# Attention inner step: another order of TensorE's work, and the zeros of the value table written by other engines

### What does this kernel compute?

```python
qkv = layernorm(x) @ qkv_w.T + qkv_b          # 2048 x 384
q, k = rope(q), rope(k)                       # 16 heads of 8
attn = softmax(einsum('bhnd,bhmd->bhnm', q, k) * 8 ** -0.5)   # 16 x 2048 x 2048
x = x + einsum('bhnm,bhmd->bhnd', attn, v) @ proj_w.T + proj_b
...
x = x + sigmoid(xr @ W_r.T) * (square(relu(xk @ W_k.T)) @ W_v.T)
x = x + linear_attention(layernorm(x))
x = x + sigmoid(xr @ W_r.T) * (square(relu(xk @ W_k.T)) @ W_v.T)
```

### What was edited?

In a step, TensorE's order goes from "first max pair, scores 0 and 1, sums, second max pair, scores 2 and 3" to "scores 0 and 1, second max pair, score 2, sums, the next step's first max pair, score 3". One first max pair is therefore issued ahead of the loop. The zeros of the value table, which GpSimd wrote in three fills after the layernorm, are written by VectorE (one half of the tiles) and ScalarE (the other half) as their first instructions; GpSimd's fill with ones and ScalarE's copy of the values wait for both. The orders of ScalarE and VectorE within a step stay as they are.

```diff
@@ gpsimd
             sides = vt[:, :, :, :].rearrange("p t (a b h) s -> p (t a) b h s", a=2, b=2)
-            pool.memset(sides[:, :, 0, :, D:], 0.0)
-            pool.memset(sides[:, :, 1, :, 0:16], 0.0)
-            link(pool.memset(sides[:, :, 1, :, 16 + D:], 0.0))
+            pool.wait_ge(zeros_s, 2)
             for b in range(2):
                 pool.memset(sides[:, :, b, :, 16 * b + D:16 * b + D + 1], 1.0)
@@ scalar, store_qv
                 act.wait_ge(qv_mm, 2 * i + 2)
+                act.wait_ge(zeros_s, 2)
@@ scalar, start
+            act.memzero(vt[:, NT // 2:, :, :]).then_inc(zeros_s, 1)
             apply_norm(0)
@@ tensor
             def step(n, kt):
                 g = n * STEPS + kt
                 ahead = g + LEAD
+                scores(n, kt, (0, 1))
                 if ahead < UNITS * STEPS:
-                    if ahead % STEPS == 0:
-                        pe.wait_ge(queries_s[ahead // STEPS % 2], turned_by(ahead // STEPS, 1))
-                    max_scores(ahead, 0)
-                scores(n, kt, (0, 1))
+                    max_scores(ahead, 1)
+                scores(n, kt, (2,))
                 if g >= LAG:
                     sums(g - LAG)
-                if ahead < UNITS * STEPS:
-                    max_scores(ahead, 1)
-                scores(n, kt, (2, 3))
+                if ahead + 1 < UNITS * STEPS:
+                    u = (ahead + 1) // STEPS
+                    if (ahead + 1) % STEPS == 0:
+                        pe.wait_ge(queries_s[u % 2], turned_by(u, 1))
+                    max_scores(ahead + 1, 0)
+                scores(n, kt, (3,))
                 for key in beside(n, kt):
                     do_beside(key)
@@ tensor, ahead of the loop
+            max_scores(LEAD, 0)
             pe.wait_ge(values_s, CHUNKS)
@@ vector, start
+            dve.memset(vt[:, 0:NT // 2, :, :], 0.0).then_inc(zeros_s, 1)
             dve.wait_ge(k_s, 16)
             dve.tensor_copy(identb[:, :], ident).then_inc(identb_s, 1)
```

More of the change, by code:

```diff
@@ L225, in build @@
         values_s = sem("values_ready")
+        zeros_s = sem("value_zeros_ready")
         q0t_s = sem("first_queries_turned")
```

### What does the profiler show before the change?

The page is one execution under the profiler, slowest core; times in us unless marked ns, Lnnn a source line. Parts: engine busy times, 40 slices in busy tenths (PEclk is TensorE's granted clock), DMA queues, the critical chain, the costliest instruction groups (busy, mean ns, idle before and its releaser), DMA issues.

```text
span 837.5 us, 12401 instructions
## 1 busy us (share of the span) xinstructions
PE 713.2 (85%) x4800; PEld 223.1 (27%) x4800; DVE 716.7 (86%) x866; ACT 603.9 (72%) x1158; POOL 102.2 (12%) x145
## 2 busy tenths in 40 slices
PE   3575899999999998999899989998999998898775
PEld 3442122222222222222222222222222222342654
DVE  5998999999999999999999999999999999670676
ACT  4453577787778877877788778777887787876034
POOL 7499600000000000000000000000000000220222
PEclk9786799999999999999999999999999999999999
DMA  3000000000000010001000101010101000000001
GB/s 110 14 2 6 20 10 16 11 16 10 17 10 16 7 20 7 20 7 20 7 20 4 23 4 23 4 23 4 23 2 26 1 14 1 13 2 0 1 1 50
DMA packets 40425, 12.26 MB, mean 15 GB/s; under 512 B 35888, under 2 KB 40112, under 8 KB 40368
## 3 DMA queue, kind: packets, MB, share of 16 engines
q1 hardware_dynamic: 40368, 11.49, 6.1%
HBM read 2.29 MB, written 1.05 MB: 4 GB/s over the span
## 4 chain that ended last, share of the span: by engine, by line
PE 58%; DVE 19%; ACT 17%; issue 3%; POOL 1%; DMA 1%; SPq 0%; DVEq 0%; ACTq 0%
PE ps L732 26%; PE ps L778 16%; ACT kn_raw L551 14%; DVE mpart L1093 11%; PE ps L720 10%; PE ps L805 2%; PE ps L660 1%; DVE stats L1008 1%; DMA x<-x_dram 1%; POOL rstd L342 1%; ACT kn_raw L540 1%; PE ps L670 1%; DVE kn_raw L1069 1%; DVE qn_raw L1107 1%; ACT xn L454 1%
## 5 line engine op out<-in xcount | busy, mean ns | idle before, releaser
L1093 DVE TENSOR_REDUCE mpart<-ps 128x2 f32<-128x1024 f32 x512 | 600.0, 1219 | 56.2 <-PE ps L720 55.6
L551 ACT ACTIVATE kn_raw<-ps 128x512 f32<-128x512 f32 x1024 | 531.9, 603 | 145.3 <-PE ps L778 144.9
L778 PE MATMUL ps<-qb,kb 64*128 64x512 bf16 x1024 | 281.3, 381 | 50.6 <-ACT kn_raw L551 48.9
L732 PE MATMUL ps<-kn_raw,vt 128*32 128x512 f32 x2048 | 273.0, 605 | 0.2 <-ACT kn_raw L551 0.2
L720 PE MATMUL ps<-kb,qa 64*128 64x512 bf16 x1024 | 202.2, 393 | 24.6 <-DVE mpart L1093 23.6
L778 PEld LDWEIGHTS ps<-qb,kb 64*128 64x128 bf16 x1024 | 73.0, 94 | 199.3 <-ACT kn_raw L551 176.8
L720 PEld LDWEIGHTS ps<-kb,qa 64*128 64x128 bf16 x1024 | 49.4, 93 | 281.8 <-issue 165.8
L341 POOL TENSOR_SCALAR ve<-mv 128x4 f32<-128x4 f32 x16 | 4.8, 302 | 681.5 <-DVE mv L1011 681.0
L732 PEld LDWEIGHTS ps<-kn_raw,vt 128*32 128x32 f32 x2048 | 40.3, 108 | 59.2 <-issue 57.2
L644 PE MATMUL ps<-kc,xn 128*128 128x128 f32 x64 | 10.4, 290 | 18.0 <-ACT xn L454 14.1
L485 ACT ACTIVATE kb<-ps 128x1024 bf16<-128x1024 bf16 x16 | 15.8, 1023 | 10.6 <-PE ps L670 10.6
(11 more groups left out here) (119 smaller groups left out, 331.3 us busy)
## 6 DMA issues: line engine op xcount, KB each, us to landing
x<-x_dram SPq DMA_DIRECT2D x4, 256.0 KB, 5.3
qb<-qn_raw SPq DMA_TRANSPOSE x64, 2.4
out_dram<-x SPq DMA_DIRECT2D x4, 256.0 KB, 2.3
qa<-qn_raw SPq DMA_TRANSPOSE x60, 2.4
w<-w_dram SPq DMA_DIRECT2D x1, 641.0 KB, 6.8
w<-w_dram SPq DMA_DIRECT2D x1, 384.0 KB, 4.7
kc<-k_dram SPq DMA_DIRECT2D x1, 192.0 KB, 2.9
```

The lines of the kernel that those rows point to most:

```text
L551: act.activation(probs[:, j % PROBS, :], ps[:, bank(key), :], ACT.Exp, scale=SCALE).then_inc(ring_used, 1)
L732: last = pe.matmul(ps[32 * h:32 * h + 32, B_OUT, :], vt[:, kt, HQ * (n % QUADS) + h, :], probs[:, j % PROBS, :], start=(kt == 0 and n % 2 ...
L778: pe.matmul(ps[:, bank(key), :], kb[rows, 2 * (n % QUADS) + h // 2, kt * P:(kt + 1) * P], qb[rows, n % 2, h // 2, :], start=True, stop=Tru ...
L1093: dve.tensor_reduce(mpart[:, n % 2, t, 2 * pr:2 * pr + 2, j], ps[:, B_PAIR + 2 * pr:B_PAIR + 2 * pr + 2, :], AX.X, ALU.max).then_inc(pair_ ...
```

### What were the times without the change?

| what | value |
| --- | --- |
| time, median of 3 runs (lowest, highest) | 837.79 us (836.82, 839.16) |
| profiled execution: its own time, its span | 839.44 us, 837.5 us |
| busy share of the span: PE, DVE, ACT, POOL | 85%, 86%, 72%, 12% |
| 130 to 720 us: busy PE, DVE, ACT of 590.00 us | 535.08, 536.02, 473.98 us |
| starts of the sums in three steps that follow one another | 401.81, 404.41, 407.02 us |
| one max reduction of a pair (512 of them) | 1219 ns, 600.0 us busy in all |
| one exponential of a score (1024 of them) | 603 ns, 531.9 us busy in all |
| GpSimd's three zero fills of `vt` (L404, L405, L406) | from 16.60 to 21.91 us, 2.66, 1.81 and 0.96 us each |
| first x in SBUF, first work of ScalarE on it | 7.38 us, 10.75 us |

### What did the forecast say?

The prediction took a loop through TensorE and ScalarE, not VectorE, to bound the steps. Start -3.7, copies +3.6 and last steps about +1 summed to +0.9 us, no real change: 838.7 us, range 834.3 to 842.3.

### Did it help?

New time over old: 1.0075, so slower.

The changed kernel takes 844.06 us (median of 4 runs, 842.57 to 845.71), beside 837.65 us for the kernel before (836.82 to 839.16): ratio 1.0075, 95% interval 1.0047 to 1.0103. It is slower, by about 6.4 us, and lies above the forecast range. The profiled execution took 842.85 us with a span of 840.9 us.

The account below looks back on a forecast made before the run.

Parts of the forecast that it names:

- the same loop of 2.60 us: Plain steps: the loop through TensorE and ScalarE only turns, so a step stays at 2.60 us.
- ScalarE's copy of the sums costs about 0.5 us seven times: Copy steps: copy and third exponential both delay the fourth, about 0.5 us, seven times, +3.6 us.
- 0 to 2 us in the last twenty steps: Last twenty steps: ScalarE's extra jobs have three exponentials instead of two before the loop closes, another 0 to 2 us.
- The same pieces follow each other: Steps: exponential, score, sums, max pair and score keep their sequence in the new order, so the same 2.60 us.
- The early zeros gain 3.7 us: Start: VectorE's first key cast falls from 4.16 to 0.43 us, the early fills falling into waits for x: -3.7 us.
- The way that the forecast named for the other side: Loop: a single score, not a pair, ahead of the sums' max pair takes 0.02 us off each step: 834.0 us.

### Why was the prediction wrong?

Forecast were 838.7 us, no real change, with a range up to 842.3 us; measured were 844.06 us, 0.75% slower. The main cause is the new order of TensorE's work. Run alone, with the zeros left as they were, it took 846.17 us beside 837.09 us, a loss of 9.1 us; the early zeros alone gained 1.8 us (835.26 us). The forecast had 3.6 us of this loss, from ScalarE's copies of the sums. It missed about 2.6 us in the steps with an extra job of TensorE and 1.7 to 2.9 us at the entry into the steps, and it gave the zeros 3.7 us where 1.8 us came.

- A plain step (one without a copy or an extra job) turns in the same loop of 2.60 us: right. It measured 2.609 us after 2.606 us. ScalarE's exponential frees one of the three PSUM banks that the scores go round, a score takes it, behind that score stand the sums (the four matmuls of exponentials and values), a max pair and the score that ScalarE waits for; the change only turns which score is which. With the scores put right behind the sums in the old order, ahead of the max pair, a step took 2.39 us and the kernel 802.91 us, which shows the loop.
- ScalarE's copy of the sums costs about 0.5 us seven times, 3.6 us: right. The seven steps went from 2.61 to 3.08 us, 3.3 us. With the copy moved behind the third exponential the changed kernel took 840.25 us instead of 844.06 us and the steps 2.61 us; with the copy put behind the first exponential, the kernel before had the same delay and took 841.90 us beside 839.03 us.
- The new order costs nothing else but 0 to 2 us in the last twenty steps: this is the step that failed. "The same pieces follow each other" was said of the plain step and taken for all of them. The last steps cost 0.3 us. But in thirteen steps TensorE does an extra job (a transpose or the projection) that takes a place in the ring of three banks; in the new order the score ahead of the sums takes over the job's bank, and so waits for ScalarE's 0.6 us copy of it as well. The three projection steps went from 3.17 to 3.70 us and the ten others from 3.10 to 3.20 us, 2.6 us in all. With the job moved from behind the fourth score to behind the first score of the step, so that a score behind the sums takes over its bank, and with the copy moved as well, they were back at 3.16 and 3.10 us and the kernel at 838.20 us beside 839.03 us.
- The sum put the entry into the steps at nothing, without a reason. From the first score to the second sums it takes 9.7 us in the changed kernel and 8.0 us before; in other runs 10.3 with the new order and 7.4 to 8.0 with the old one. One max pair more, at VectorE's pace of 1.13 us, stands ahead of the first sums, and that stretch grew by 1.2 to 1.6 us; the rest goes with the first sums, which took up to 1.93 us at a granted clock of 0.50 (1.2 GHz) instead of 1.06 to 1.29 us. This was read from traces, and no run changed the entry alone.
- The early zeros gain 3.7 us: right in kind, too large in size. The first cast on VectorE went from 4.16 to 0.43 us, and the same came of letting GpSimd fill later (835.00 us beside 838.07 us), so it was the meeting of cast and fills. But the time fell by 1.8 us with the change's own zeros and by 3.1 us with the later fills. Two things were not reckoned with. The cast does not always lose 3.7 us: in one run with the fills in their old place it took 1.51 us and the next cast 1.26 us, a loss of 1.9 us together. And the early fills do not stand wholly in time in which VectorE waits for x: it took up x at 5.11 us instead of 4.34 us, of which 0.23 us was left at the first cast. How much each takes from the gain is open.

With these sizes the sum reads: copies 3.3, extra jobs 2.6, entry 1.7 to 2.9, plain and last steps 1.0, less 1.8 to 3.1 for the zeros: +5.5 to +8.0 us, around the measured +6.4 us. The way that the forecast named for the other side, 0.02 us less a step, did not come: no plain step got shorter.

### What carries over to other kernels?

When an order of work is turned within a loop, follow every kind of step and not only the plain one: for each extra job ask which later piece takes over its buffer, and whether that piece stands ahead of the long work or behind it. The period that no engine filled (2.60 us here, with 2.36 us for the busiest) was a loop, and it got shorter only when something was taken out of it; putting the score that ScalarE waits for ahead of the max pair took 34 us off, while turning the loop as it was took nothing. The same copy of 0.60 us was free where it fell into a wait of its engine and cost 0.47 us where it did not, and it was another engine's order that took the wait away from under it.

### What did the runs show of the hardware?

VectorE's cast of 128x512 values to bf16 took 4.16 us in the kernel before, while three GpSimd fills ran one after the other, and 0.43 us with no GpSimd instruction beside it. It ended 0.28 us after the last of them had ended at 21.91 us, so it was held up through all three and not only through the one that was running when it was due. Two other runs show the same 4.16 us, but one run does not: there the cast came between the first and the second fill and took 1.51 us, and the second fill took 2.08 instead of 1.81 us. The reductions from PSUM beside the same fills, in the kernel that fills later, took 1217 ns, as long as elsewhere (1220 ns). Runs of one and the same kernel spread by about 5 us here (834.68 to 839.56 us for the kernel before in one group), while the plain steps are equal to a hundredth; TensorE's granted clock at the entry is one thing that differed between them: from 84 to 90 us, where TensorE has been waiting for VectorE's reductions, it was 0.50 (the level of 1.2 GHz) in the kernel before, in the changed one and with the order alone, but on average 0.83 with the zeros alone. From 130 to 720 us it was 1.00 in all of these.
